# Routed heads of a fused two-layer kernel: probabilities normalized before the value product and transposed on TensorE, small work spread over GpSimd and TensorE, all engines in a new order

**Profiler page.** How to read it: one execution, slowest core, us unless ns; L and a number is a source line. 1 busy time by engine, 2 the same in 40 slices (tenths; PEclk the granted TensorE clock), 3 DMA queues, 4 the chain that set the end, 5 groups by cost and what they waited for, 6 DMA issues and landing times. The chain is left out here.

```text
span 1301.3 us, 30853 instructions
## 1 busy us (share of the span) xinstructions
PE 1141.3 (88%) x9562; PEld 782.3 (60%) x9563; DVE 1052.4 (81%) x2450; ACT 812.2 (62%) x1730; POOL 596.9 (46%) x1017
## 2 busy tenths in 40 slices
PE   3766379999971789999999999999999999999995
PEld 2655257666650456666666666666666666666652
DVE  6788979999985588888888888888888878888871
ACT  3555357777760256667666767676667666776663
POOL 4586757776772333334334443444343434343310
PEclk9566689999995699999999999999999999999997
DMA  9511111111110332232223222332233222322310
GB/s 257 146 42 36 36 36 48 45 45 45 46 40 21 83 78 61 72 89 72 65 73 87 73 65 72 80 80 65 72 82 78 65 73 76 84 65 70 75 35 10
DMA packets 147952, 89.23 MB, mean 69 GB/s; under 512 B 73057, under 2 KB 137057, under 8 KB 147553
## 3 DMA queue, kind: packets, MB, share of 16 engines
q1 hardware_dynamic: 143712, 78.92, 23.7%
q0 software_dynamic: 4096, 8.53, 2.3%
HBM read 55.91 MB, written 31.47 MB: 67 GB/s over the span
## 5 line engine op out<-in xcount | busy, mean ns | idle before, releaser
L1398 DVE TENSOR_REDUCE bm<-PS 128x16 f32<-128x1024 f32 x256 | 312.4, 1221 | 58.7 <-PE PS L1750 58.0
L1621 ACT ACTIVATE PT<-PS 128x1024 f32<-128x1024 f32 x256 | 262.4, 1025 | 97.8 <-PE PS L1762 97.8
L1772 PE MATMUL PS<-PT,V 128*32 128x256 f32 x2048 | 137.7, 386 | 0.0
L1875 PE MATMUL PS<-Vf,PTr 128*128 128x65 f32 x1024 | 127.9, 278 | 0.0
L1875 PEld LDWEIGHTS PS<-Vf,PTr 128*128 128x128 f32 x1024 | 119.1, 191 | 13.5 <-issue 13.5
L1602 ACT ACTIVATE PTr<-PS 128x1024 f32<-128x1024 f32 x64 | 65.6, 1024 | 86.8 <-PE PS L1860 86.8
L1762 PE MATMUL PS<-QS,KS 51*128 51x256 bf16 x1024 | 99.7, 273 | 6.3 <-ACT PT L1621 4.6
L1233 POOL CAST parts<-rest 128x512 bf16<-128x512 f32 x32 | 19.6, 611 | 186.6 <-DVE rest L1379 186.6
L1750 PE MATMUL PS<-KS,QS 48*128 48x256 bf16 x1024 | 99.5, 272 | 4.2 <-DVE bm L1398 4.2
L1219 POOL TENSOR_TENSOR zt<-zt,S 128x256 f32<-128x256 f32 x32 | 23.2, 726 | 169.7 <-DVE zt L1318 169.7
L1420 DVE TENSOR_REDUCE nmf<-PS 128x4 f32<-128x1024 f32 x64 | 78.1, 1221 | 19.7 <-PE PS L1833 19.7
(11 more groups left out here) (248 smaller groups left out, 2814.9 us busy)
## 6 DMA issues: line engine op xcount, KB each, us to landing
wsel<-in_qkv_w SPq DMA_DIRECT2D x128, 96.0 KB, 2.5
parts_dram<-parts SPq DMA_DIRECT2D x32, 384.0 KB
QS<-parts_dram SPq DMA_DIRECT2D x64, 96.0 KB
KS<-parts_dram SPq DMA_DIRECT2D x64, 96.0 KB
xs_dram<-zero_t SPq DMA_DIRECT2D x1, 4752.0 KB, 26.7
xs_t<-xs_dram SPq DMA_DIRECT2D x72, 66.0 KB, 1.8
ys_dram<-ys_t SPq DMA_DIRECT2D x72, 64.0 KB, 1.6
QS<-parts_dram SPq DMA_DIRECT2D x64, 64.0 KB
```

The source lines that it names most:

```text
L1398: dve.tensor_reduce(bm[:, i // 2, :, 2 * (i % 2):2 * (i % 2) + 2, :].rearrange("p q r b -> p r q b"), bS.rearrange("p (r q b k) -> p r q b ...
L1621: act.activation(PT[i % 4][:, :, :], bT.rearrange("p (r k) -> p r k", r=2), ACT.Exp).then_inc(s_exp, 1)
L1772: last = pe.matmul(bC[j * VC:(j + 1) * VC, 0:SEQ], V2[q][:, kt, 4 * g + j, :], PT[(2 * g + j // 2) % 4][:, j % 2, kt * SEQ:(kt + 1) * SEQ] ...
L1875: last = pe.matmul((bF1, bF2)[i][:, at:at + RD + 1], PTr[i][:, j, kt * SEQ + qt * P:kt * SEQ + (qt + 1) * P], Vf[q % 2][:, kt, 2 * i + j, ...
```

**Timings so far.**

| | before |
|---|---|
| median time | 1303.05 us |
| the profiled execution's own time | 1303.33 us |
| its span | 1301.3 us |
| TensorE busy | 1141.3 us, 88% |
| VectorE busy | 1052.4 us, 81% |
| ScalarE busy | 812.2 us, 62% |
| GpSimd busy | 596.9 us, 46% |
| mean granted TensorE clock | 0.93 |

**Computes.**

```python
g = gates of the 4 chosen heads                    # top 4 of 16 per batch
Qk, Kk, Vk = (chosen heads of x @ W + b) * g       # 4 heads x 256 x 64
scores = einsum('bksd,bktd->bkst', Qk, Kk) / 8
attn = softmax(scores, axis=-1)                    # 4 x 256 x 256
out = einsum('bkst,bktd->bksd', attn, Vk)
gate = silu(concat(out) @ Wo + bo)
x = x + s * gate                                   # s: the 16-head attention
```

**Change tried.** The routed scores are no longer computed twice. They stand once with queries on the partitions, one pair in bS and the other in bT. ScalarE takes the exponential with the row maximum as its bias, in four calls of 256 columns for each pair, and each call also gives its row sum. GpSimd inverts the sums (a power of -1) and multiplies the probabilities. TensorE transposes them in 16 tiles of 128x128, four copies of VectorE bring them to SBUF, and the value product has the values stationary (64 columns) and 256 columns of probabilities moving, so that its output already is what the projection wants. The transposes of the maxima and of the result, and the division on VectorE, are gone. The output bias is added by TensorE as a product with ones of three bf16 parts, instead of by VectorE. The layer norm's application, the negated router maxima, the gated biases and the difference of maxima move from VectorE to GpSimd. The lists of all engines have a new order, with one step less in the pipeline (B + 4 instead of B + 5).

```diff
-        Vf = two("Vf", [P, TB, RK, RD + 1])
-        nmf = sb("nmf", [P, 2, 2, TB])
-        nmf_r = sb("nmf_rest", [P, 2, 2, TB])
-        mpf = two("mpf", [P, TB, P], bf16)
-        mTf = two("mTf", [P, SEQ], bf16)
-        onesb = sb("onesb", [P, P], bf16)
+        Vf = two("Vf", [P, TB, RK, RD])
+        nmf = sb("nmf", [P, 2, TB, 2])
+        minus1 = sb("minus1", [P, NU])
+        lsum = sb("lsum", [P, 2, TB, 2])
+        linv = sb("linv", [P, 2, TB, 2])
+        Pr = two("Pr", [P, TB, 2, SEQ])
         PTr = two("PTr", [P, 2, TB * SEQ])
-        linv = sb("linv", [P, 2, TB * 2])
-        On = sb("On", [P, TB, RK, RD])
...
@@ GpSimd
+            def ln_apply(t, n, q):
...
+                    last = pool.tensor_scalar(xn1[q % 2][:, j:j + 1, :], X[:, bass.ds(t * TB + j, 1), :],
+                                             mva[:, j, 0:1], rs[:, j:j + 1], ALU.subtract, ALU.mult)
...
+            def head_norm(t, n, q, u):
+                i, qt = u // 2, u % 2
+                if qt == 0:
+                    pool.wait_ge(s_rex, 2 * t + i + 1)
+                    pool.tensor_tensor(linv[:, i, :, :].rearrange("p q j -> p (q j)"), lsum[:, i, :, :].rearrange("p q j -> p (q j)"),
+                                       minus1[:, :], ALU.pow).then_inc(s_li, 1)
+                    pool.wait_ge(s_li, 2 * t + i + 1)
+                pool.tensor_tensor(Pr[i][:, qt, :, :], Pr[i][:, qt, :, :],
+                                   linv[:, i, qt, :].unsqueeze(2).broadcast_to([P, 2, SEQ]),
+                                   ALU.mult).then_inc(s_pn, 1)
...
@@ VectorE
             def head_max(t, n, q, i):
                 dve.wait_ge(s_fs, 2 * t + i + 1)
-                after(dve, s_fms, 2 * t + i - 1)
-                dve.tensor_reduce(nmf[:, i, :, :], bS.rearrange("p (j q k) -> p j q k", j=2, q=TB), AX.X, ALU.max,
-                                  negate=True).then_inc(s_fm, 1)
-
-            def head_out(t, n, q, i):
-                dve.wait_ge(s_of, 2 * t + i + 1)
-                after(dve, s_otp, t)
-                o = (bF1, bF2)[i][:, 0:TB * 2 * (RD + 1)].rearrange("p (q j d) -> p q j d", q=TB, d=RD + 1)
-                ch = Chain(dve, s_ofc, 1, 2 * t + i)
-                ch(dve.reciprocal(linv[:, i, :].rearrange("p (q j) -> p q j", q=TB), o[:, :, :, RD]))
-                ch.end()
-                dve.tensor_tensor(On[:, :, 2 * i:2 * i + 2, :], o[:, :, :, 0:RD],
-                                  linv[:, i, :].rearrange("p (q j) -> p q j", q=TB).unsqueeze(3)
-                                  .broadcast_to([P, TB, 2, RD]), ALU.mult).then_inc(s_on, 1)
-
-            def routed_out(t, n, q):
-                dve.wait_ge(s_wop, t + 1)
-                after(dve, s_g2, t)
-                dve.tensor_tensor(y2[:, :, :], bF2[:, 0:TB * D].rearrange("p (j n) -> p j n", j=TB),
-                                  bo_b[:, :].unsqueeze(1).broadcast_to([P, TB, D]), ALU.add).then_inc(s_y2, 1)
+                after(dve, s_rex, 2 * (t - 1) + i + 1)
+                dve.tensor_reduce(nmf[:, i, :, :].rearrange("p q j -> p j q"),
+                                  bR[i].rearrange("p (j q k) -> p j q k", j=2, q=TB), AX.X, ALU.max, negate=True).then_inc(s_fm, 1)
+
+            def head_pt(t, n, q, u):
+                i, qt = u // 2, u % 2
+                dve.wait_ge(s_fpt, NU * t + u + 1)
+                after(dve, s_of, 2 * (t - 1) + i + 1)
+                dve.tensor_copy(PTr[i][:, :, :].rearrange("p j (k a) -> p j k a", k=TB)[:, :, :, qt * P:(qt + 1) * P],
+                                bF[i].rearrange("p (j k a) -> p j k a", j=2, k=TB)).then_inc(s_ptc[i], 1)
...
@@ VectorE, end of the step list
+                if run2:
+                    block_max(*batch2, 6)
+                if run0:
+                    ln_stats(*batch0)
+                if run2:
+                    block_max(*batch2, 7)
+                if run2:
+                    head_pt(*batch2, 2)
+                    row_max(*batch2)
+                if run1:
+                    head_max(*batch1, 0)
+                if run2:
+                    head_pt(*batch2, 1)
+                if run2:
+                    head_pt(*batch2, 3)
+                if run1:
+                    head_max(*batch1, 1)
...
@@ ScalarE
-            def head_max_rows(t, n, q, i):
...
-            def head_exp(t, n, q, i):
...
+            def head_exp(t, n, q, i):
-                after(act, s_of, 2 * t + i - 1)
-                act.activation(PTr[i][:, :, :], bT.rearrange("p (j k) -> p j k", j=2), ACT.Exp).then_inc(s_rex, 1)
-
-            def head_ot(t, n, q):
-                act.wait_ge(s_otp, t + 1)
+                act.wait_ge(s_fm, 2 * t + i + 1)
+                after(act, s_fpt, NU * (t - 1) + 2 * i + 2)
+                scored = bR[i].rearrange("p (j q k) -> p j q k", j=2, q=TB)
+                for qt in range(TB):
+                    for j in range(2):
+                        last = act.activation(Pr[i][:, qt, j, :], scored[:, j, qt, :], ACT.Exp,
+                                              bias=nmf[:, i, qt, j:j + 1], accum_out=lsum[:, i, qt, j:j + 1])
+                last.then_inc(s_rex, 1)
+
+            def head_ot(t, n, q, i):
+                act.wait_ge(s_of, 2 * t + i + 1)
                 after(act, s_wop, t)
-
-                for i in range(2):
-                    last = act.activation(OTf[:, i, :], bF1[:, i * SEQ:(i + 1) * SEQ], ACT.Identity,
-                                          scale=gc[q % 2][:, i, 2:3], bias=gb[q % 2][:, i, 2:3])
-                last.then_inc(s_otf, 1)
+                act.activation(OTf[:, i, :], bF[i][:, 0:SEQ], ACT.Identity,
+                               scale=gc[q % 2][:, i, 2:3], bias=gb[q % 2][:, i, 2:3]).then_inc(s_otf, 1)
 
...
@@ TensorE
-                        last = pe.matmul(bS[:, (j * TB + qt) * SEQ:(j * TB + qt + 1) * SEQ],
+                        last = pe.matmul(bR[i][:, (j * TB + qt) * SEQ:(j * TB + qt + 1) * SEQ],
                                          Qf[rows, i, qt * P:(qt + 1) * P], Kf[rows, i, :], start=True, stop=True)
                 last.then_inc(s_fs, 1)
 
-            def transpose_head_max(t, n, q, i):
-                pe.wait_ge(s_fms, 2 * t + i + 1)
-                if i == 0:
-                    after(pe, s_an, 2 * t - 3)
+            def head_pt(t, n, q, u):
+                i, qt = u // 2, u % 2
+                pe.wait_ge(s_pn, NU * t + u + 1)
+                if qt == 0:
+                    after(pe, s_an, 2 * (t - 2) + i + 1)
                 else:
-                    pe.wait_ge(s_fmt, 2 * t + 1)
-                for qt in range(TB):
-                    last = pe.transpose(bF1b[:, qt * P:(qt + 1) * P], mpf[i][:, qt, :], identb[:, :])
-                last.then_inc(s_fmp, 1)
-
-            def head_shifted(t, n, q, i):
-                pe.wait_ge(s_fmt, 2 * t + i + 1)
-                if i == 0:
-                    after(pe, s_exp, HP * (t - 1))
-                else:
-                    pe.wait_ge(s_rex, 2 * t + 1)
-                for kt in range(TB):
-                    at = [(j * TB + kt) * SEQ for j in range(2)]
-                    for j in range(2):
-                        rows = slice(RD * j, RD * j + RD)
-                        pe.matmul(bT[:, at[j]:at[j] + SEQ], onesb[rows, :], mTf[i][rows, :], start=True, stop=False)
-                    for j in range(2):
-                        rows = slice(RD * j, RD * j + RD)
-                        last = pe.matmul(bT[:, at[j]:at[j] + SEQ], Kf[rows, i, kt * P:(kt + 1) * P], Qf[rows, i, :],
-                                         start=False, stop=True)
-                last.then_inc(s_rst, 1)
+                    pe.wait_ge(s_ptc[i], 2 * t + 1)
+                for j in range(2):
+                    for kt in range(TB):
+                        at = (j * TB + kt) * P
+                        last = pe.transpose(bF[i][:, at:at + P], Pr[i][:, qt, j, kt * P:(kt + 1) * P], ident[:, :])
+                last.then_inc(s_fpt, 1)
 
             def head_out(t, n, q, i):
                 pe.wait_ge(s_fv, t + 1)
-                pe.wait_ge(s_rex, 2 * t + i + 1)
-                if i == 0:
-                    pe.wait_ge(s_fmt, 2 * t + 2)
-                else:
-                    after(pe, s_an, 2 * (t - 1))
+                pe.wait_ge(s_ptc[i], 2 * t + 2)
+                for kt in range(TB):
+                    for j in range(2):
+                        last = pe.matmul(bF[i][RD * j:RD * j + RD, 0:SEQ], Vf[q % 2][:, kt, 2 * i + j, :],
+                                         PTr[i][:, j, kt * SEQ:(kt + 1) * SEQ], start=(kt == 0), stop=(kt == TB - 1))
+                last.then_inc(s_of, 1)
+
+            def routed_out(t, n, q):
+                pe.wait_ge(s_otf, 2 * t + 2)
                 for qt in range(TB):
-                    for j in range(2):
-                        at = (2 * qt + j) * (RD + 1)
-                        for kt in range(TB):
-                            last = pe.matmul((bF1, bF2)[i][:, at:at + RD + 1],
```

(124 more changed lines are left out.)

239 lines of the change are left out of this document (87 added, 152 removed).

**Forecast.** TensorE bounded the kernel before; afterwards three engines and two bank pairs near 20 to 21 us would together set a 22.7 us step. Saving 2.7 times 31, some 84 us, plus about 6 from the drain, gave 1213 us, range 1175 to 1262.

**After the run.** Run time went down by 2.5%.

The changed kernel took 1271.66 us (median of four runs, 1267.88 to 1274.3), beside 1302.69 us for the kernel before (median of four): a ratio of 0.9752, 95% interval 0.9728 to 0.9776. It is faster, by about 31 us, a third of the 90 us that were forecast and outside the range. The profiled execution is the fastest of the four, 1267.88 us.

A forecast was written before the change was run, and what follows sets the result against it.

The forecast's parts named there:

- TensorE set the pace: Layer one of the kernel before: TensorE bounds, busy 128.98 of 130 us, ahead of VectorE 108, ScalarE 90, GpSimd 51.
- TensorE's work would fall by 4.2 us a batch, from 25.2 to 21: TensorE per batch: about 7.2 and 1.2 us removed, about 3.0 and 1.2 added, leaving about 21 of 25.2.
- The step before was taken for 25.4 us: Layer one of the kernel before: 5.1 batches in the 130 us stretch, so a batch takes about 25.4 us.
- VectorE would fall from 21.1 to 20 us: VectorE per batch: gives away about 3.5 us, takes four copies of 0.6 us, so 21.1 becomes about 20, plus gaps.
- ScalarE at 19 or 20 us and GpSimd at about 17: Per batch: ScalarE rises from 17.6 with eight short calls, GpSimd from 10 with 5.8 us of multiplication.
- Three engines and two bank pairs near 20 to 21 us, in fixed order, should give a step of about 22.7: Steady part of layer one: these near-equal loads give a step of about 22.7 us, saving 2.7 in each of 31.
- A shorter drain was to give 6 us: End of the pipeline: the shorter drain saves about 6 us beyond the steady steps' some 84.
- The rival, a step of 26 us from the new chain through single banks: Steady part: exponentials, GpSimd, transposes and copies make TensorE wait; step 26 us, about 1320 in all; chance of slower 0.06.

**Why the prediction was right in its direction and wrong in its size.**

The kernel became 31 us faster (1302.69 to 1271.66) where 90 were forecast. The main cause: TensorE's work fell by 3.0 us a batch, and 1.7 us of that came back as time between its pieces, most of it in three new waits, so that a step of the pipeline went from 26.1 to 24.8 us.

**TensorE set the pace, and its relief made the kernel faster: right.** With half of the routed value product left out of the changed kernel the time fell by another 15 us (1271.66 to 1256.39). With ScalarE's row sums left out (1.65 us a batch) it fell by 5 us, and with most of GpSimd's multiplication left out (3.2 us) by 1, and the commonest step not at all. No run relieved an engine of the kernel before; of TensorE's waits there, 1.6 us were to be seen in a stretch of 577.

**TensorE's work would fall by 4.2 us a batch, from 25.2 to 21: a term too large.** It fell by 3.0. The prediction added up the busy times of groups of matmuls. Each group's busy time has at its end the tail of its last matmul, under which the next group already runs, so what goes with a short group was counted too high. From the start of one piece to the start of the next (the shortest such distances in the trace) the kernel before has 24.7 us of pieces and the kernel after 21.7 (the transposes of the attention, behind which TensorE waits in every step, taken at their 0.32 us of before). The removed ones were 6.8 us, not 8.4: 3.67 for the old value product, 1.73 for the second scores, 0.44 for the products with ones, 0.96 for the transposes of maxima and result. The added ones were 1.97 for the 16 transposes (3.0 said), 1.88 for the value product (1.2 said: a matmul in f32 is two instructions in the trace, and the prediction counted eight where sixteen run) and 0.16 for the bias; the other 0.2 us are small differences of pieces that did not change. The Trainium skill says in "Perfetto Trace Analysis", section "Identifying the Most-Contended Engine", that the busy share of matmuls is not a good measure of how near TensorE is to its limit, since pipelined instructions look smaller in the trace. The trace agrees that it is not, though here the share was too large: 24.7 us of pieces in a step of 26.1 showed as 128.98 busy of 130.

**The step before was taken for 25.4 us; it was 26.1.** The stretch of 130 us holds 5.0 batches, and 5.1 were counted.

**VectorE would fall from 21.1 to 20 us: missed.** In the same 130 us it went from 108.1 to 113.5 us busy; with the steps of 26.1 and 24.8 to 25 us, that is 21.7 and 21.8 us a batch. What it gave away was worth 3.6 us (3.5 said). The four copies took 2.64 (0.68 each instead of 0.6, with small overlaps), and 0.82 us are on three operations that did nothing new: the two on the gates of the chosen heads grew from 235 to 456 ns and the one on the gated expert outputs (zt) from 415 to 795 (means over the whole kernel). ScalarE at 19 or 20 us and GpSimd at about 17 were right: 98.5 and 89.0 us busy in the 130 are 18.9 and 17.1 a batch.

**"Three engines and two bank pairs near 20 to 21 us, in fixed order, should give a step of about 22.7": the step that failed.** It went from sums of work to a step with a flat allowance, 1.7 us above TensorE's 21. The step came out at 24.81, 3.1 us above TensorE's own 21.7, so the allowance was 1.4 us too small, some 43 us in 31 steps. The other two errors, 0.7 us too little for the step before and 0.7 too little for TensorE after, cancel in the saving. The same 1.4 us can be read as differences: TensorE's work fell by 1.2 us less than counted, and what is not its work grew by 1.7 us (1.4 to 3.1) where the prediction let it grow by 1.5 (0.2 to 1.7). That the growth was nearly met was luck, as the prediction named no wait that would make it; and it took the 1.4 us that were already in the step before for work, since they showed as busy. TensorE now waits three times in every step at fixed places, 0.43 us for a block maximum, 0.57 for Kf (the keys of the routed pair that VectorE scales by the gates) and about 0.5 for an exponential, by the distance between starts; the rest of the 3.1, 1.6 us, is short waits and changes from piece to piece, of which the kernel before had 1.4. The first two are at the end of a stretch of VectorE's list that also has zt, a new copy and the gates, and these are held by GpSimd.

**One of the new waits was traced to its source by runs.** VectorE's operations on gates and zt are held while GpSimd, which has more and differently placed work, runs an addition, and they stand on the loop from TensorE's block scores over VectorE back to TensorE. With GpSimd's two operations on the residual moved behind its small product on the biases of the chosen heads, and most of its multiplication of the probabilities left out, the gates and rs (a small VectorE operation on the variances for the layer norm) were free of the hold, the wait for the block maximum was gone, and the step fell from 24.81 to 24.33 us, the time to 1256.3. Either edit alone left the step at 24.8: the multiplication did not hold the gates, and the late residual freed them (456 to 222 ns) but gave a hold to rs (170 to 777 ns) and made GpSimd late with the layer norm that TensorE then waited for. And with copies of 8 instead of 128 columns, steps of one execution took 24.24 us when the second gates operation came ahead of GpSimd's addition and 24.81 when it did not. The hold, with what it makes late, explains about 0.5 us a step, 15 us in all. Moving ready transposes ahead of the product that waits for Kf gave another 0.17. Without the hold the step would still have been 1.6 us above the 22.7 that were forecast.

The Trainium skill says in "SBUF — State Buffer", section "Who interferes with whom", that a VectorE instruction with two inputs in SBUF contends with a GpSimd instruction that reads SBUF, and one in a two-port mode with GpSimd, and that the one that issues first has the shared ports for its whole length. The trace agrees: the gates and zt (two SBUF inputs) end 0.03 to 0.3 us behind GpSimd's addition, while the reductions from PSUM stay at 1.22 us and the copies from PSUM at 0.68 beside whatever GpSimd runs. The operation on rs has one SBUF input; in which mode it ran no trace shows.

**A shorter drain was to give 6 us: missed.** One step less in the pipeline moved nothing at the two ends together. From the last batch's layer-norm statistics to the end it took 85.3 us before and 83.3 after, 2 us less, but from the first batch's statistics to its routed maximum 24.4 instead of 22.0.

**The rival, a step of 26 us from the new chain through single banks, did not come.** TensorE waited 0.0 us for the multiplied probabilities in the steady part; it waited elsewhere.

What stays open: the half microsecond that TensorE waits for an exponential in each step, which no run touched (in the timeline ScalarE's short work for the router, 822.71 to 823.28, stands between that exponential and the one before it); why Kf comes late, for which TensorE still waited 8.5 us in 24 steps with gates and rs free, beside 9.5 in 23 in the changed kernel; the hold on zt (0.43 us), which stayed in all runs; and whether, with the residual late, the hold on rs or GpSimd's lateness by itself took the gain, since the multiplication that holds rs and the one that delays the next piece are the same. With the residual late and copies of 32 columns the step was 24.39 with both still there (rs at 705 ns, and 4.6 us of waits for the layer norm in 12 steps).

**What to carry to other kernels.**

When one engine is relieved in a pipeline of fixed order, follow the loop that will then be tight, from the relieved engine through the others and back, and price each operation on it, instead of taking the largest sum of work. A busy share of 99% does not mean that there is no slack: price TensorE's pieces by the distance from start to start, before and after. Before small work goes to GpSimd, list the short VectorE operations on SBUF that will run beside it, those with two SBUF inputs first: an operation of 0.22 us on the loop can come to cost all that is left of GpSimd's instruction. When an edit frees such a hold and nothing is gained, look for the same hold on the next operation before giving up the theory.

**What the runs showed of the hardware that was not expected.**

- A VectorE operation on six columns took 0.22 us alone and up to 0.80 us beside GpSimd's addition of 256 columns (0.72 us); one on two columns went from 0.17 to 0.80 us beside a multiplication. Its reciprocal of one column, in the same place, stayed at 0.15 us.
- GpSimd's power of -1 on four columns took 1.04 us, as long as its multiplication of 512 columns with a broadcast factor (1.04 us), and its power of -1/2 on two columns 0.70 us.
- ScalarE's exponential of 256 columns took 0.47 us and its accumulator read 0.21: 5.3 us for eight of both, against 2.05 for two of 1024 columns. They were off the loop: without the reads the commonest step stayed at 24.81 us.
